# Truncation to int8 from the rounded value, its difference and the sign, and the last down projection summed in two banks by column halves

### What is the reference?

```python
def _L1_ffn_ref(x, w_gate, w_up, w_down):     # weights are ternary-quantized already
    xf = x.astype(jnp.float32) / 128.0
    gate = jnp.einsum('bsh,ih->bsi', xf, w_gate)          # HIDDEN = 512, INTER = 1376
    up = jnp.einsum('bsh,ih->bsi', xf, w_up)
    inter = jax.nn.silu(gate) * up
    inter_q = jnp.trunc(jnp.clip(inter * 128.0, -128.0, 127.0)).astype(jnp.int8)
    down = jnp.einsum('bsi,hi->bsh', inter_q.astype(jnp.float32), w_down)
    out = jnp.trunc(jnp.clip(down * 128.0, -128.0, 127.0)).astype(jnp.int8)
    return out

x = x + _layernorm(_L1_ffn_ref(_layernorm(x, axis=-1), L1_ffn_w_gate, L1_ffn_w_up, L1_ffn_w_down), axis=-1)
```

### Which lines change?

The truncation no longer takes magnitudes. Before: the magnitude, rounded to int16 with a bound of 128; one less where the rounding went up; times the sign; at most 127. After: the value itself, bounded to -128 and 127 and rounded to int16 (`rnd`); the difference `rnd - value`; the difference times the sign; one in the sign's direction where that is over zero; `rnd` minus that. ScalarE writes the sign alone. In the last layer's down projection the 512 output columns are summed as two halves in two PSUM banks, with matmuls of 256 columns, and the first half of the last two groups is finished ahead of the second. The factor of 128 is put on the transposed tiles when ScalarE copies them out, and was put on the magnitudes before.

```diff
--- before.py
+++ after.py
@@ -75,6 +75,7 @@
 
 T_IN0, T_IN1, T_IN2, T_IN3 = 0, TT, 2 * TT, 3 * TT
 
+OUT_HALVES = slice(0, D // 2), slice(D // 2, D)
 OUT_PARTS = slice(0, 5 * D // 8), slice(5 * D // 8, D)
 
 A_MIX, A_FFN0, A_ATT, A_FFN1 = 0, TT, 2 * TT, 2 * TT + 1
@@ -195,11 +196,10 @@
         idle = sb("idle", [P, P], BF16)
 
 
-        mag = prod[:, 1]
         sgn, rnd = (sil[:, 1].bitcast(BF16).rearrange("p (a m) -> p a m", a=2)[:, a] for a in range(2))
         rnd = rnd.bitcast(I16)
-        over, floor = (prob[:].bitcast(BF16).rearrange("p (a m) -> p a m", a=2)[:, a] for a in range(2))
-        signed = sb("signed", [P, D], BF16)
+        diff, over = (prob[:].bitcast(BF16).rearrange("p (a m) -> p a m", a=2)[:, a] for a in range(2))
+        step = sb("step", [P, D], BF16)
         quant = sb("quant", [P, 2, 2 * P], BF16)
         quantT = [part[:, 2 * a:2 * a + 2] for part in (pT_hi, pT_lo) for a in range(2)]
 
@@ -240,8 +240,8 @@
             "scored maxed max_scaled exp_done summed eps_scaled diag_hi_ready diag_lo_ready")
         prob_transposed, pT_hi_ready, pT_lo_ready = sems("prob_transposed pT_hi_ready pT_lo_ready")
         mixed, oT_hi_ready, oT_lo_ready = sems("mixed oT_hi_ready oT_lo_ready")
-        gu1_ready, silu1_done, prod1_ready, mag_ready, sgn_ready, trunc_step, quant_ready = sems(
-            "gu1_ready silu1_done prod1_ready mag_ready sgn_ready trunc_step quant_ready")
+        gu1_ready, silu1_done, prod1_ready, sgn_ready, rnd_ready, diff_ready, over_ready, step_ready, quant_ready = sems(
+            "gu1_ready silu1_done prod1_ready sgn_ready rnd_ready diff_ready over_ready step_ready quant_ready")
         quant_transposed, quantT_ready, down1_done, u_ready = sems(
             "quant_transposed quantT_ready down1_done u_ready")
 
@@ -302,6 +302,10 @@
         def last_T(h):
 
             return acc[:, 2 * h, 0:2 * P].rearrange("p (k m) -> p k m", k=2)
+
+        def out_bank(h):
+
+            return acc[:, 1 - h, 0:D // 2]
 
         def quant_bank(j):
 
@@ -691,8 +695,8 @@
                 act.wait_ge(quant_transposed, j + 1)
                 if j >= 4:
                     act.wait_ge(down1_done, j - 3)
-                S.copy(quantT[j % 4][:, 0:n],
-                       quant_bank(j)[:, 0:n * P].rearrange("p (i m) -> p i m", i=n)).then_inc(quantT_ready, 1)
+                S.activation(quantT[j % 4][:, 0:n], quant_bank(j)[:, 0:n * P].rearrange("p (i m) -> p i m", i=n),
+                             ACT.Copy, scale=QSCALE).then_inc(quantT_ready, 1)
 
 
             for j, group in enumerate(GROUPS):
@@ -713,7 +717,6 @@
                 act.wait_ge(prod1_ready, j + 1)
                 if j >= 1:
                     act.wait_ge(quant_ready, j)
-                S.activation(mag[:, 0:n * P], prod[:, 0, 0:n * P], ACT.Abs).then_inc(mag_ready, 1)
                 S.activation(sgn[:, 0:n * P], prod[:, 0, 0:n * P], ACT.Sign).then_inc(sgn_ready, 1)
                 if 2 <= j < NGRP - 1:
                     transposed_group(j - 2)
@@ -723,13 +726,11 @@
             S.activation(x[:, 0], y[:, 0], ACT.Identity, bias=mean_own[:]).then_inc(x_shifted, 1)
             transposed_group(NGRP - 2)
             transposed_group(NGRP - 1)
-            act.wait_ge(acc_ready, A_FFN1 + 1)
             act.wait_ge(quant_ready, NGRP)
-            halves = slice(0, D // 2), slice(D // 2, D)
-            for c in halves:
-                S.activation(mag[:, c], acc[:, 1, c], ACT.Abs, scale=QSCALE).then_inc(mag_ready, 1)
-            for c in halves:
-                S.activation(sgn[:, c], acc[:, 1, c], ACT.Sign).then_inc(sgn_ready, 1)
+            for h, c in enumerate(OUT_HALVES):
+                act.wait_ge(acc_ready, A_FFN1 + h + 1)
+                act.wait_ge(diff_ready, NGRP + h + 1)
+                S.activation(sgn[:, c], out_bank(h), ACT.Sign).then_inc(sgn_ready, 1)
 
 
         @block.vector
@@ -1069,33 +1070,28 @@
                 down_low(g)
 
 
-            def truncate(width, dst, done, parts, first):
-
-
-
-
-                cs = [slice(p * width // parts, (p + 1) * width // parts) for p in range(parts)]
-
-                def wait_step(step, p):
-
-                    dve.wait_ge(trunc_step, 4 * first + (step - 1) * parts + p + 1)
-
-                for p, c in enumerate(cs):
-                    dve.wait_ge(mag_ready, first + p + 1)
-                    V.tensor_scalar(rnd[:, c], mag[:, c], 128.0, None, ALU.min).then_inc(trunc_step, 1)
-                for p, c in enumerate(cs):
-                    wait_step(1, p)
-                    V.tensor_tensor(over[:, c], mag[:, c], rnd[:, c], ALU.is_lt).then_inc(trunc_step, 1)
-                for p, c in enumerate(cs):
-                    wait_step(2, p)
-                    V.tensor_tensor(floor[:, c], rnd[:, c], over[:, c], ALU.subtract).then_inc(trunc_step, 1)
-                for p, c in enumerate(cs):
-                    wait_step(3, p)
-                    dve.wait_ge(sgn_ready, first + p + 1)
-                    V.tensor_tensor(signed[:, c], floor[:, c], sgn[:, c], ALU.mult).then_inc(trunc_step, 1)
-                for p, c in enumerate(cs):
-                    wait_step(4, p)
-                    V.tensor_scalar(dst[:, c], signed[:, c], 127.0, None, ALU.min).then_inc(done, 1)
+            def rounded(n, src, c):
+                if n >= 1:
+                    dve.wait_ge(quant_ready, min(n, NGRP))
+                V.tensor_scalar(rnd[:, c], src, -128.0, 127.0, ALU.max, ALU.min).then_inc(rnd_ready, 1)
+
+            def difference(n, src, c):
+                dve.wait_ge(rnd_ready, n + 1)
+                V.tensor_tensor(diff[:, c], rnd[:, c], src, ALU.subtract).then_inc(diff_ready, 1)
+
+            def outward(n, c):
+                dve.wait_ge(diff_ready, n + 1)
+                dve.wait_ge(sgn_ready, n + 1)
+                V.tensor_tensor(over[:, c], diff[:, c], sgn[:, c], ALU.mult).then_inc(over_ready, 1)
+
+            def step_back(n, c):
+                dve.wait_ge(over_ready, n + 1)
+                V.scalar_tensor_tensor(out=step[:, c], in0=over[:, c], scalar=0.0, in1=sgn[:, c],
+                                       op0=ALU.is_gt, op1=ALU.mult).then_inc(step_ready, 1)
+
+            def truncated(n, dst, c, done):
+                dve.wait_ge(step_ready, n + 1)
+                V.tensor_tensor(dst, rnd[:, c], step[:, c], ALU.subtract).then_inc(done, 1)
 
             for j, group in enumerate(GROUPS):
                 n = len(group)
@@ -1110,7 +1106,13 @@
 
                 if j >= 2:
                     dve.wait_ge(quant_transposed, j - 1)
-                truncate(n * P, quant[:, j % 2], quant_ready, 1, j)
+                c = slice(0, n * P)
+                dve.wait_ge(prod1_ready, j + 1)
+                rounded(j, prod[:, 0, c], c)
+                difference(j, prod[:, 0, c], c)
+                outward(j, c)
+                step_back(j, c)
+                truncated(j, quant[:, j % 2, c], c, quant_ready)
                 if j < len(LATE):
                     gate_low(LATE[j])
                     up_low(LATE[j])
@@ -1118,7 +1120,16 @@
                     down_low(NG - 1)
 
 
-            truncate(D, y[:, 2], z_ready, 2, NGRP)
+            for h, c in enumerate(OUT_HALVES):
+                dve.wait_ge(acc_ready, A_FFN1 + h + 1)
+                rounded(NGRP + h, out_bank(h), c)
+                difference(NGRP + h, out_bank(h), c)
+            outward(NGRP, OUT_HALVES[0])
+            step_back(NGRP, OUT_HALVES[0])
+            outward(NGRP + 1, OUT_HALVES[1])
+            truncated(NGRP, y[:, 2, OUT_HALVES[0]], OUT_HALVES[0], z_ready)
+            step_back(NGRP + 1, OUT_HALVES[1])
+            truncated(NGRP + 1, y[:, 2, OUT_HALVES[1]], OUT_HALVES[1], z_ready)
             e = NORM["ffn1", 0]
             for h in range(2):
                 dve.wait_ge(z_ready, h + 1)
@@ -1393,15 +1404,19 @@
                     ins = nc.tensor.transpose(quant_bank(j)[:, tok(q)], quant[:, j % 2, tok(q)], ident_bf[:])
                 ins.then_inc(quant_transposed, 1)
 
-            def down1(j):
+            def down1_half(j, h):
                 for i in GROUPS[j]:
                     wait_d_split(pe, NI + i)
                 pe.wait_ge(quantT_ready, j + 1)
                 for q, i in enumerate(GROUPS[j]):
-                    w_hi, w_lo = down_parts(NI + i)
-                    nc.tensor.matmul(acc[:, 1], quantT[j % 4][:, q], w_hi, start=i == 0, stop=False)
-                    ins = nc.tensor.matmul(acc[:, 1], quantT[j % 4][:, q], w_lo, start=False, stop=i == NI - 1)
-                ins.then_inc(down1_done if j < NGRP - 1 else acc_ready, 1)
+                    w_hi, w_lo = (w[:, OUT_HALVES[h]] for w in down_parts(NI + i))
+                    nc.tensor.matmul(out_bank(h), quantT[j % 4][:, q], w_hi, start=i == 0, stop=False)
+                    ins = nc.tensor.matmul(out_bank(h), quantT[j % 4][:, q], w_lo, start=False, stop=i == NI - 1)
+                return ins
+
+            def down1(j):
```

(7 more changed lines are left out.)

### What does the profiler show before the change?

The page is one execution under the profiler, slowest core; times in us unless marked ns, Lnnn a source line. Parts: engine busy times, 40 slices in busy tenths (PEclk is TensorE's granted clock), DMA queues, the critical chain, the costliest instruction groups (busy, mean ns, idle before and its releaser), DMA issues.

```text
span 179.8 us, 2768 instructions; the slowest of 8 cores (176.6 to 179.8 us)
## 1 busy us (share of the span) xinstructions
PE 158.4 (88%) x957; PEld 135.8 (76%) x957; DVE 128.7 (72%) x263; ACT 87.6 (49%) x160; POOL 60.1 (33%) x61
## 2 busy tenths in 40 slices
PE   7159797999999999999999999999999999997620
PEld 7047675899999888888888999998798878765410
DVE  1346899985977547397795567297998878887663
ACT  3112376256755743459354425123767965644520
POOL 0023339782343659155271235122314520000001
PEclk9755999999999999999999999999999999999985
DMA  6898899332065502989948531100000512000001
GB/s 142 86 230 239 216 284 332 110 149 62 0 233 180 175 0 15 317 262 403 317 113 320 184 119 48 69 2 2 4 0 0 174 65 58 0 0 0 4 0 60
DMA packets 9663, 22.36 MB, mean 124 GB/s; under 512 B 1584, under 2 KB 2096, under 8 KB 9648
## 3 DMA queue, kind: packets, MB, share of 16 engines
q1 hardware_dynamic: 9648, 22.17, 40.5%
HBM read 21.90 MB, written 0.26 MB: 123 GB/s over the span
## 4 chain that ended last, share of the span: by engine, by line
PE 59%; issue 16%; DVE 10%; SPq 5%; DMA 5%; ACT 1%; POOL 1%; POOLq 0%; DVEq 0%
PE ring L1157 12%; PE ring L1154 12%; PE ring L1153 12%; PE acc L1145 5%; PE acc L1146 5%; PE acc L1147 5%; DMA x<-x_in_dram 5%; DVE stats L742 3%; SPq L352 3%; PE acc L1164 2%; SPq L353 1%; ACT y L573 1%; DVE y L757 1%; PE acc L1157 1%; DVE mv L745 1%
## 5 line engine op out<-in xcount | busy, mean ns | idle before, releaser
L423 POOL TENSOR_TENSOR wgu_lo<-raw_gu,wgu_hi 128x512 fp32r<-128x512 f32 x18 | 28.8, 1604 | 35.9 <-ACT wgu_hi L523 35.9
L1154 PE MATMUL ring<-xT_hi,wgu_lo 128*128 128x256 f32 (+1 forms) x120 | 35.6, 318 | 0.0
L1153 PE MATMUL ring<-xT_hi,wgu_hi 128*128 128x256 f32 (+1 forms) x120 | 35.5, 318 | 0.0
L417 POOL TENSOR_TENSOR rstd<-var_eps,minus_half 128x1 f32<-128x1 f32 x19 | 11.0, 579 | 54.7 <-DVE var_eps L1129 27.6
L1153 PEld LDWEIGHTS ring<-xT_hi,wgu_hi 128*128 128x128 f32 x120 | 22.8, 190 | 2.0
L1154 PEld LDWEIGHTS ring<-xT_hi,wgu_lo 128*128 128x128 f32 x120 | 22.8, 190 | 1.9
L1157 PE MATMUL ring<-xT_lo,wgu_hi 128*128 128x256 f32 (+1 forms) x120 | 23.5, 318 | 0.0
L820 DVE TENSOR_TENSOR wgu_lo<-raw_gu,wgu_hi 128x512 fp32r<-128x512 f32 x18 | 17.9, 992 | 7.7 <-ACT wgu_hi L523 7.7
L523 ACT CAST wgu_hi<-raw_gu 128x1024 fp32r<-128x1024 f32 x21 | 22.0, 1049 | 2.7 <-DMA raw_gu<-ffn_gu_dram 2.7
L551 ACT CAST g_hi<-prod 128x256 fp32r<-128x256 f32 (+2 forms) x17 | 8.0, 471 | 30.1 <-DVE prod L903 30.1
L840 DVE TENSOR_TENSOR wd_lo<-raw_d,wd_hi 128x512 fp32r<-128x512 f32 x16 | 20.7, 1301 | 0.0
(11 more groups left out here) (206 smaller groups left out, 332.6 us busy)
## 6 DMA issues: line engine op xcount, KB each, us to landing
raw_gu<-ffn_gu_dram SPq DMA_DIRECT2D x22, 512.0 KB, 4.7
raw_d<-ffn_d_dram SPq DMA_DIRECT2D x22, 256.0 KB, 4.9
x<-x_in_dram SPq DMA_DIRECT2D x4, 256.0 KB, 6.4
raw_gu<-mask_dram SPq DMA_DIRECT2D x4, 256.0 KB, 9.0
raw_gu<-w_mix_dram SPq DMA_DIRECT2D x4, 256.0 KB, 9.2
raw_gu<-w_qkv_dram SPq DMA_DIRECT2D x1, 768.0 KB, 4.3
bo<-b_o_dram SPq DMA_DIRECT2D x1, 256.0 KB, 4.2
raw_gu<-w_o_dram SPq DMA_DIRECT2D x1, 256.0 KB, 4.7
```

The costliest lines, as they stand in the source:

```text
L417: G.tensor_tensor(rstd[:, e:e + 1], var_eps[:, e:e + 1], minus_half[:], ALU.pow).then_inc(rstd_ready, 1)
L423: G.tensor_tensor(lo[:, 0].rearrange("p k m -> p (k m)"), raw_gu[:, r, 0:KC * P], f32(hi[:, 0].rearrange("p k m -> p (k m)")), ALU.subtrac ...
L1153: nc.tensor.matmul(dst, w[0], m[0], start=start and q == 0, stop=False)
L1154: nc.tensor.matmul(dst, w[late], m[1 - late], start=False, stop=False)
```

### What were the times without the change?

| what | us |
|---|---|
| median of 3 runs (range) | 181.33 (179.86 to 183.03) |
| the profiled execution, its own time | 181.68 |
| its span, slowest core (all cores) | 179.8 (176.6 to 179.8) |
| TensorE busy | 158.4 (88%) |
| VectorE busy | 128.7 (72%) |
| ScalarE busy | 87.6 (49%) |
| GpSimd busy | 60.1 (33%) |

### Did it help?

Faster: a run takes 0.6% less time than it did.

| | before | after |
|---|---|---|
| median of 20 runs | 181.54 us | 180.34 us |
| the profiled execution, its own time | 181.68 us | 180.47 us |
| its span, slowest core (all cores) | 179.8 (176.6 to 179.8) | 178.7 (174.2 to 178.7) |
| VectorE busy | 128.7 us | 131.3 us |
| ScalarE busy | 87.6 us | 85.2 us |

The ratio after to before is 0.994, with a 95% interval of 0.9916 to 0.9963: 0.7 to 1.5 us faster. That is within 2%, and the median lies inside the forecast range.

A forecast was written before the change was run, and what follows sets the result against it. VectorE was taken to set the pace in the last layer's six groups, idle only while waiting for ScalarE's magnitude. Groups 1.6 plus tail 0.2 gave 1.8 us less: 181.3 - 1.8 = 179.5 us, between 177.8 and 181.6.

The forecast's parts named there:

- The pace of the groups: Last layer's six groups: about 2.8 us of VectorE's waiting for magnitudes gone, 1.2 us of instruction cost added, 1.6 us less.
- The price of the masked sign: VectorE's truncation: a scalar_tensor_tensor of 0.42 to 0.45 us replaces a plain product of 0.29 us, 0.14 more each.
- The sign not waited for: Truncation in the groups: ScalarE's sign comes during VectorE's rounding and difference, so VectorE should not wait for it.
- The tail: Output after the last down matmuls: some 2.6 us follow the second half's completion instead of 2.8, 0.2 us less.
- The two banks: Last down sums in column halves: first half complete about 0.7 us earlier, VectorE starting on it without ScalarE.
- The other side: Slower case: masked sign and int16/float32 operations 0.3 us dearer each, or sign late every group; 6 x 0.6 us, about 182.5 us.
- The sum: Whole kernel: 1.6 us from the loop plus 0.2 us from the tail, 1.8 us less, 181.3 to 179.5 us.

### Why was the prediction right in sum, and where a step of it failed?

The main cause of the 1.2 us is that VectorE, which sets the pace of the six groups in the last layer, no longer waits for ScalarE's magnitude. Before, it stood 3.1 us in six waits; after, not at all. With the changed steps in the six groups alone, these took 17.70 us instead of 19.25, and the kernel 180.03 us beside 182.18 for the kernel before. With the magnitudes written all the same but not waited for, they took 17.78 us: it is the wait, not ScalarE's work.

The forecast range, 177.8 to 181.6 us, would have held the kernel before too (181.54 us), so that the time fell inside it says little. What bears the forecast out is the stretch of the six groups; the tail went the other way than forecast.

**The pace of the groups: right.** The forecast was 1.6 us less: 2.8 us of waiting gone, 1.2 us of dearer instructions added. Measured: 1.54 us less. The rounding starts 2.64 us sooner behind the products, all six together, and the five steps from there take 1.11 us more. Between the product's end and the rounding 0.03 to 0.09 us a group are left, some 0.4 us in all, where the forecast left 0.3. From one product to the next, third to fourth group: 3.82 us before (158.30 to 162.12), 3.56 us after (157.99 to 161.55).

**The price of the masked sign: right.** The masked sign is the step that gives one in the sign's direction where the product of difference and sign is over zero. It was taken at 0.42 to 0.45 us from two instructions of the same kind on float32; it took 0.42 us on bfloat16. The closing subtraction took 0.29 us, as forecast. That the price carried over although the type was half as wide is no matter of course: the plain product of two bfloat16 tensors takes 0.29 us on 256 columns and 0.23 us on 128, 0.06 us for 128 columns more, where the masked sign takes 0.42 and 0.29 us, 0.13 us for as many. The Trainium skill, VectorE: DVE Perf Modes, section "The perf-mode tier table (the rule you actually need)", has `tensor_tensor` at twice the base rate on bfloat16. The product's rows agree with that; the masked sign's slope is twice the product's, about one column in a nanosecond.

**The sign not waited for: right.** ScalarE starts it with VectorE's rounding (both at 155.00 us in the second group), and it is over at 155.42 us, 0.37 us before the multiply that needs it.

**The tail: wrong.** The forecast was 0.2 us less; measured was 0.27 us more, with the changed tail alone (1.26 and 3.59 us instead of 2.21 and 2.37) as with the whole change. Two sizes failed. The second half of the sums was taken to be complete when the whole had been, 1.76 us after the last quantized tile; it took 1.93 us. The last twelve down matmuls of 256 columns took 1.78 us (168.85 to 170.63) where six of 512 columns had taken 1.61 (170.20 to 171.81), for the same columns. In part that is a second slow start. In the first half the four matmuls of the fifth group run out, the last of them starting at 169.29, as ScalarE ends the copy of the last group's transposed tile at 169.30; the next matmul starts at 169.44 and takes 0.20 us to the one behind it, where the others take 0.12. By these starts that is 0.11 of the 0.17 us, an estimate. Before, the fifth group's matmuls of 512 columns went on to 171.19, past the end of that copy at 170.64. And from the second half to the statistics 2.92 us passed instead of the forecast 2.6. The forecast had named only the masked signs and the dependent steps as longer there. But on the output the value is read from PSUM: the rounding of 256 columns takes 0.42 us from PSUM and 0.29 us from SBUF. And the closing subtraction writes float32 and takes 0.42 us instead of 0.29. Three such instructions lie in this stretch, so an estimate from these rows is 3 x 0.13 = 0.39 us more than at the prices of the groups. From start to start, for the two halves together:

| step of the output's truncation, us | before | after |
|---|---|---|
| rounding | 0.49 | 0.91 |
| comparison / difference | 0.66 | 0.68 |
| subtraction / multiply | 0.41 | 0.53 |
| times sign / masked sign | 0.40 | 0.79 |
| minimum / closing subtraction | 0.41 | 0.68 |
| sum | 2.37 | 3.59 |

So VectorE's chain grew by 1.22 us, and the 0.95 us by which it starts earlier did not pay for it (2.21 to 1.26 us after the last quantized tile: 0.42 us for the magnitude, the rest because the first half is complete 1.22 us after that tile and the whole was at 1.76). The shares of the steps are read from the rows; no run changes one of them alone. The Trainium skill, VectorE: DVE Perf Modes, section "Why PSUM operands drop a tier", says that a float32 operand in PSUM runs at the base rate; the trace agrees, 0.42 us against 0.29 us for the same operation. In the old tail ScalarE's magnitude brought the value to SBUF, where two roundings took 0.49 us together instead of 0.91: that was a service of the removed instruction that the forecast overlooked.

**The two banks: one of two gains foreseen.** The forecast put the gain of the split at the earlier first half, 0.7 us. That half was complete 0.71 us ahead of the second, but only 0.54 us sooner than the whole had been. With the changed steps but one bank, the tail took 6.09 us instead of 4.85: 0.56 us by the later start, and 0.68 us because ScalarE's signs had to wait until VectorE had read the bank for the last time. The Trainium skill, PSUM — Partial Sum Buffer, section "PSUM bank collisions raise a hardware error", is why that order was put in: two engines may not read one bank in the same partitions at once. No run here shows such a collision; what the order costs is the 0.68 us.

**The other side.** The way to a slower kernel named in the forecast was operations on int16 and float32 and a masked sign each 0.3 us dearer than taken, or a late sign in every group. Neither came: the operation on int16 and float32 took 0.43 us as the comparison before (0.42), and the sign was early. The 182.5 us given for that case was also added up wrong: 6 x 0.6 = 3.6 us on top of 179.5 us is 183.1 us.

**The sum.** 1.8 us less was forecast; the traces show 1.29 us less (25.86 to 24.57 us from the first product to the update of x), the runs 0.7 to 1.5 us. The median of 180.34 us stands 0.84 us above the forecast 179.5: 0.47 us of that is the tail, 0.06 us the groups, and 0.21 us that the kernel before itself had its median at 181.54 over 20 runs instead of the 181.33 of the three that the forecast started from. The rest is that the runs gave 1.20 us less where the traces have 1.29.

### What carries over to other kernels?

A wait between two engines inside a chain that sets the pace is worth its whole length, even where the steps that replace it are dearer: 2.64 us less waiting was bought with 1.11 us more work here. But price the new steps where they will run: in a group the five steps took 0.20 us more than the old five, while on the output, in two halves, they took 1.22 us more, with the rounding reading PSUM and the closing subtraction writing float32. Where a change has two parts, as the groups and the tail here, ask of each alone whether it pays: the groups' part alone was 0.27 us better in the trace than both. The old five steps on the output with the sums in two banks were not run; whether that pays stays open.

### What did the runs show of the hardware that had not been expected?

The masked sign, scalar_tensor_tensor with all tensors bfloat16 in SBUF, took 0.42 us on 256 columns and 0.29 us on 128, the same as the difference with its float32 input (0.43 and 0.29 us); the plain product of two bfloat16 tensors took 0.29 and 0.23 us. The difference took as long from PSUM (0.42 us) as from SBUF (0.43 us), while the rounding took 0.42 us from PSUM and 0.29 us from SBUF.

In the profiled execution of the kernel before, TensorE's granted clock fell on two of the eight cores just ahead of the tail. Busy times and clock of core 4 in two stretches, columns as the view names them:

```profile
core 4: us, PE busy (x) PEld busy (x) DVE busy (x) ACT busy (x) POOL busy (x), PEclk, DMA share, GB/s
155.00:161.30 6.30, 5.44 (x30) 4.34 (x30) 4.92 (x15) 3.23 (x9) 0.00 (x0) 1.00 0.00 0
161.30:166.50 5.20, 4.31 (x15) 2.90 (x16) 3.92 (x13) 2.90 (x9) 0.00 (x0) 0.73 0.01 3
```

PEclk is the granted clock as a share of 2.4 GHz. It was at 2.4 GHz in the first stretch, in which TensorE was busy for 5.44 of 6.30 us, and in the second it was partly at 1.2 GHz: a down matmul of 512 columns shows as 0.63 us there instead of 0.39. These two cores needed 2.74 and 2.75 us from the last quantized tile to the first rounding instead of 2.2. On none of the 40 cores profiled of the kernel after and of the four experiments did the clock fall ahead of the last down matmul, those with the old groups and the new tail included, so what sets it off stays open. It is no part of the 1.29 us, which compares a core that did not have it.
